# Attention with 32-column value products and 128-column maxima's transposes, without full-array products ahead of the transposed scores

## The chip, the cores and the metric

The kernel runs on one core of a Trainium2 chip. The metric is the device time of one execution, in microseconds. TensorE (PE in the profile) multiplies matrices, VectorE (DVE), ScalarE (ACT) and GpSimd (POOL) do the elementwise work, and SyncE's queue (SP) issues the DMAs.

## What is computed

Two transformer layers over 8 sequences of 512 positions and 128 features. The first layer has attention with 16 heads of 8 features and a feed-forward network on quantized numbers; the second has attention of the same form and eight experts whose outputs are added. Cut to the attention of the second layer, which the first does alike:

```python
q, k, v = map(split_heads, (q, k, v))          # 16 heads of 8
q = q * dh ** (-0.5)
sim = jnp.einsum('bhid,bhjd->bhij', q, k)
sim = jnp.where(causal_mask, mask_value, sim)
m = jnp.max(sim, axis=-1, keepdims=True)
e = jnp.exp(sim - m)
num = jnp.einsum('bhij,bhjd->bhid', e, v)
den = jnp.sum(e, axis=-1, keepdims=True) + eps
out = num / den
```

## The kernel before

The stages follow one another: a projection with the first layer's feed-forward network (`project`, to about 178 us), the first attention (`attend`, to about 585 us), a second projection (to about 720 us), the second attention woven into the experts (`attend_moe`, to about 1560 us) and `finish`.

Attention works on quads of four heads, 32 in a layer. Only the causal blocks are computed. For a quad:

- `scores`, called by `S(g, s)`, s from 0 to 11: queries by keys, from stacks `st` of 36 of the array's rows (line 143). Two heads lie in different halves of the rows. VectorE adds the mask and takes each query's maximum (line 182).
- VectorE negates the maxima into `nm` in two parts (lines 194 and 199), which are 8 columns that lie in 72 a block.
- `maxima_rows(g)`: four transposes of `nm` on TensorE (line 1042, and 1341 in the second attention) turn the negated maxima into rows. ScalarE copies the 8 rows that matter, and a DMA writes them into the stacks (`load_maxima`, SP).
- `keys_by_queries`, called by `T(g, n)`, n from 0 to 5: the scores once more, transposed, with the maxima already subtracted (line 153). T(g, 0) waits for that DMA; each T waits until ScalarE has emptied its pair of banks. ScalarE takes the exponential, GpSimd clears what the mask forbids.
- `values_by_probs`, called by `PV(g, kb)`, kb from 0 to 3: the exponentials by the values (line 172). Each of the four heads gets its own 32 of the bank's partitions. A head's stationary operand has 9 columns of V: 8 of values and one of ones, whose product is the denominator.

In `attend`, `keep_warm` puts two products of a 128 by 128 identity with the 512 columns of the mask (bfloat16) ahead of every T, into the same banks, which T then overwrites (line 161). `attend_moe` has no such products.

The order on TensorE is written out by hand. For quad g in `attend`: the transposes of g; S(g+1, 2); T(g-1, 3); S(g+1, 3); T(g-1, 4); S(g+1, 4) and 5; T(g-1, 5); S(g+1, 6) to 8; T(g, 0); PV(g-1, 0); S(g+1, 9); T(g, 1); PV(g-1, 1); S(g+1, 10); PV(g-1, 2) and 3; S(g+1, 11); T(g, 2); S(g+2, 0) and 1. Then come the transposes of g+1, which wait for VectorE's negations of that quad. Behind the last quad's transposes there are nine T and two rounds of PV.

V holds 9 columns a head for all heads, blocks and sequences, 4608 in all; GpSimd fills it with ones at the start (line 404), and the projections write the values over them (line 578). `nm` is filled with zeros once (line 399).

Of the kernel before, what the change touches and what calls it, by code (L numbers as in the profile page):

```python
# [24 lines left out]
F32R = mybir.dt.float32r  # L25
# [6 lines left out]
B, N, D = 8, 512, 128  # L32
HEADS, HD = 16, 8
EXPERTS = 8
P = 128
NT = N // P
# [6 lines left out]
PLANES, HALVES = 2, 2  # L43
HEADS_A_QUAD = PLANES * HALVES
QUADS_A_BATCH = HEADS // HEADS_A_QUAD
# [4 lines left out]
PLAIN_ROWS, IMAGE_ROWS = MROWS + 2 * HD, MROWS + 3 * HD  # L50
HALF = P // 2
MAXIMA = HEADS_A_QUAD * 2
M_COLS = HALF + MAXIMA
IMAGE_SLOTS = (((0,), (0, 2)), ((1,), (1,)))
RH, LAG = 4, 3
NEG = -1.0e30
# [2 lines left out]
MAGIC = 1.5 * 2.0 ** 20  # L59
TINY = 2.0 ** -126  # L60
VW = 32

START = 2

# [13 lines left out]
def width(kb):  # L78
    return N - P * kb
# [75 lines left out]
    return ins  # L155


def keep_warm(nc, pair, identb, mask):

    for r in range(HALVES):  # L160
        nc.tensor.matmul(pair[:, r, :], identb[:, :], mask[:, :], start=True, stop=True)


def values_by_probs(nc, pv_bank, V, E, g, kb, slots):

    n, col = next((n, col) for n, unit in enumerate(UNITS) for block, col in unit if block == kb)
    w = width(kb)
    for c in range(HEADS_A_QUAD):
        j, r = c // HALVES, c % HALVES
        v = ((g // QUADS_A_BATCH * NT + kb) * HEADS + HEADS_A_QUAD * (g % QUADS_A_BATCH) + c) * (HD + 1)  # L170
        at = EXP_AT[n] + EXP_WIDTH[n] * r + col
        ins = nc.tensor.matmul(pv_bank[VW * c:VW * c + HD + 1, N - w:N], V[:, v:v + HD + 1],  # L172
                               E[:, (PLANES * g + j) % slots, at:at + w], start=kb == 0, stop=kb == NT - 1)
    return ins

# [33 lines left out]
def build(nc, x, wq0, wk0, wv0, bq0, bk0, bv0, wo0, bo0, w_fc, b_fc, w_proj, b_proj,  # L209
          wq1, wk1, wv1, wo1, wg, wu, wd, out):  # L210
    st_d = nc.dram_tensor("stack_d", [B, QUADS_A_BATCH, HALVES * IMAGE_ROWS, PLANES, 2, N], F32, kind="Internal").ap()
    o_d = [nc.dram_tensor(f"o{layer}_d", [B, HEADS, VW, N], F32, kind="Internal").ap() for layer in range(2)]
    fb_d = nc.dram_tensor("fc_bias_parts_d", [PARTS, FFN], BF16, kind="Internal").ap()

    with ExitStack() as keep:
        def sb(name, shape, dt=F32):
            return keep.enter_context(nc.sbuf_tensor(name, shape, dt))

        ident, identb, mask = sb("ident", [P, P]), sb("identb", [P, P], BF16), sb("mask", [P, N], BF16)
        pairs = [keep.enter_context(nc.psum_tensor(f"bank_pair{i}", [P, 2, N], F32)) for i in range(2)]  # L220
        banks = [pairs[i // 2][:, i % 2, :] if i < 4 else keep.enter_context(nc.psum_tensor(f"bank{i}", [P, N], F32)) for i in range(8)]

        V, nm = sb("V", [P, B * NT * HEADS * (HD + 1)]), sb("nm", [P, NT, M_COLS], F32R)
        xs, sel = sb("xs", [P, B * N]), sb("sel", [P, 2, P])
        xT = sb("xT_hi", [P, B * N], F32R), sb("xT_lo", [P, B * N], F32R)
        consts = ident, mask, V, nm
        with ExitStack() as layer:
            outputs = layer.enter_context(nc.sbuf_tensor("at", [P, B, N], F32)), layer.enter_context(nc.sbuf_tensor("den", [P, N], F32))
            at_in = [layer.enter_context(nc.semaphore(f"at_in{i}")) for i in range(2)]
            project(nc, 0, xs, None, ident, identb, mask, sel, banks, V, nm, st_d, None, None, fb_d,  # L230
                    (wq0, wk0, wv0, bq0, bk0, bv0), None, (x, w_fc, b_fc, w_proj, b_proj, bo0))
            attend(nc, pairs, banks, consts, identb, st_d, o_d[0], outputs, at_in)
            project(nc, 1, xs, xT, ident, identb, mask, sel, banks, V, nm, st_d, outputs, at_in, fb_d,
                    (wq1, wk1, wv1, None, None, None), wo0, None)
        acc = sb("acc", [P, B * N])
        attend_moe(nc, xT, acc, (wg, wu, wd), pairs, banks, consts, st_d, o_d[1])
        finish(nc, xs, acc, ident, sel, banks, wo1, o_d[1], out)


def project(nc, layer, xs, xT, ident, identb, mask, sel, banks, V, nm, st_d, outputs, at_in, fb_d, w, wo_in, ffn):  # L240
# [5 lines left out]
    with ExitStack() as ctx:  # L246
# [228 lines left out]
        def _(dve):  # L475
# [98 lines left out]
            def values(b):  # L574
                dve.wait_ge(qkv_ready, START + 3 * b + 3)
                for t in range(NT):
                    heads = V[:, bass.ds((b * NT + t) * HEADS * (HD + 1), HEADS * (HD + 1))].rearrange("p (h d) -> p h d", h=HEADS)
                    ins = nc.vector.tensor_tensor(heads[:, :, 0:HD], V_bank[:, bass.ts(t, D)].rearrange("p (h d) -> p h d", h=HEADS),
                                                  bv[:, :].rearrange("p (h d) -> p h d", h=HEADS), ALU.add)
                ins.then_inc(v_ready, 1)  # L580
# [303 lines left out]
            schedule(pe, before, batch, after)  # L884


def attend(nc, pairs, banks, consts, identb, st_d, o_d, outputs_in, at_in):


    with ExitStack() as ctx:  # L890
        def sb(name, shape, dt=F32):
            return ctx.enter_context(nc.sbuf_tensor("a0_" + name, shape, dt))
# [4 lines left out]
        ident, mask, V, nm = consts  # L897
# [10 lines left out]
        pv_bank = banks[7]  # L908
# [22 lines left out]
        def T_pair(g, n):  # L931
            return pairs[(UNITS_A_QUAD * g + n) % 2]
# [96 lines left out]
        @block.tensor  # L1029
        def _(pe):  # L1030
            def S(g, s):
                j, n, r = s // 6, s // 2 % 3, s % 2
                if s == 0:
                    pe.wait_ge(stack_in[g % STACKS], STACK_LOADS * (g // STACKS + 1))
                if S_place(g, s) >= 3:
                    pe.wait_ge(*consumed(S_place(g, s) - 3))
                scores(nc, S_bank(g, s), st, g % STACKS, n, r, j).then_inc(S_ready, 1)

            def maxima_rows(g):
                pe.wait_ge(nm_ready, g + 1)  # L1040
                for t in range(NT):
                    ins = nc.tensor.transpose(M_bank(g)[0:M_COLS, bass.ts(t, P)], nm[:, t, :].bitcast(F32), ident[:, :])
                ins.then_inc(mT_ready, 1)

            def T(g, n):
                if n == 0:
                    pe.wait_ge(mrow_in, MAX_LOADS * (g + 1))
                if UNITS_A_QUAD * g + n >= 2:
                    pe.wait_ge(exp_done, UNITS_A_QUAD * g + n - 1)
                keep_warm(nc, T_pair(g, n), identb, mask)  # L1050
                keys_by_queries(nc, T_pair(g, n), st, g % STACKS, n % 3, n // 3).then_inc(T_ready, 1)

            def PV(g, kb):
                if kb == 0:
                    pe.wait_ge(masked, UNITS_A_QUAD * (g + 1))
                    if g > 0:
                        pe.wait_ge(O_copied, g)
                ins = values_by_probs(nc, pv_bank, V, E, g, kb, PAIR_SLOTS)
                if kb == NT - 1:
                    ins.then_inc(pv_done, 1)  # L1060

            pe.wait_ge(pv_set, 1)
            for s in range(SCORES):
                S(0, s)
            for g in range(QUADS):
                more = g + 1 < QUADS
                if g == 0:
                    S(1, 0)
                    S(1, 1)
                maxima_rows(g)  # L1070
                if more:
                    S(g + 1, 2)
                if g > 0:
                    T(g - 1, 3)
                if more:
                    S(g + 1, 3)
                if g > 0:
                    T(g - 1, 4)
                if more:
                    S(g + 1, 4)  # L1080
                    S(g + 1, 5)
                if g > 0:
                    T(g - 1, 5)
                if more:
                    S(g + 1, 6)
                    S(g + 1, 7)
                    S(g + 1, 8)
                T(g, 0)
                if g > 0:
                    PV(g - 1, 0)  # L1090
                if more:
                    S(g + 1, 9)
                T(g, 1)
                if g > 0:
                    PV(g - 1, 1)
                if more:
                    S(g + 1, 10)
                if g > 0:
                    PV(g - 1, 2)
                    PV(g - 1, 3)  # L1100
                if more:
                    S(g + 1, 11)
                T(g, 2)
                if g + 2 < QUADS:
                    S(g + 2, 0)
                    S(g + 2, 1)
            for n in range(3, UNITS_A_QUAD):
                T(QUADS - 1, n)
            for kb in range(NT):
                PV(QUADS - 1, kb)  # L1110
# [410 lines left out]
```

## Time and profile before

| what | us |
|---|---|
| median of 2 runs | 1609.08 |
| the runs | 1599.7 and 1618.46 |
| the profiled execution | 1603.46 |
| its span, first to last instruction | 1601.8 |
| PE busy | 1432.8 |
| DVE busy | 1136.1 |
| ACT busy | 787.9 |
| POOL busy | 677.3 |

The profile is of one execution. Its mean granted TensorE clock is 0.922 of full speed; the clock takes two levels, 1.00 (2.4 GHz) and 0.50 (1.2 GHz). A stretch of the timeline is given by its start and end in us from the first instruction. Matmuls overlap in the records: the time from the start of one group to the start of the next is what a group takes, and the duration shown is longer. "PEld" is the load of the stationary operand. "128*9" is the array's rows by columns that a matmul uses, and a product of float32 operands shows as two instructions.

### The profile page before, as it was taken

Reading aid. Unit: us, or ns where it says so; the run is one execution under the profiler, and the core shown is the slowest. Engines: PE = TensorE matmul, PEld = TensorE weight load, DVE = VectorE, ACT = ScalarE, POOL = GpSimd, SP = SyncE. Lnnn points to the kernel's source line nnn. Section 1 sums busy time; section 2 is a strip of 40 time slices with the busy share of each in tenths; the row PEclk is TensorE's granted clock in tenths of the full one; section 3 lists DMA queues with packets and bytes.
Section 4 is the critical chain, followed back from the end, with each engine's and each line's share of the span. In section 5 each row is a group of like instructions: output and inputs, shape, how many; then the busy total and the mean of one; then the engine's idle time right before and its main releaser. Section 6 shows DMA issues by size and latency. Waiting matters only on the chain. (4 is left out here: it accounts for less than half of the span.)

```text
span 1601.8 us, 23490 instructions
## 1 busy us (share of the span) xinstructions
PE 1432.8 (89%) x7944; PEld 820.6 (51%) x7944; DVE 1136.1 (71%) x3279; ACT 787.9 (49%) x1183; POOL 677.3 (42%) x784
## 2 busy tenths in 40 slices
PE   2788699999999965649999999999999999999996
PEld 1444334444444423426665656666666666666654
DVE  4887647677776726738787878777878787878753
ACT  2333235555555531216565656565656565655650
POOL 5554112222222213435455555555555554555440
PEclk9666559999999987859999999999999999999998
DMA  4222313333333212451112111111120211111003
GB/s 126 85 73 73 93 39 76 88 76 90 81 81 88 56 49 68 137 143 42 39 30 57 31 53 35 39 49 39 30 58 30 58 30 39 29 39 35 25 14 114
DMA packets 55333, 97.55 MB, mean 61 GB/s; under 512 B 8999, under 2 KB 19372, under 8 KB 52398
## 3 DMA queue, kind: packets, MB, share of 16 engines
q1 hardware_dynamic: 55214, 96.06, 23.1%
q8 instruction: 63, 1.03, 0.3%
q14 instruction: 56, 0.46, 0.1%
HBM read 51.98 MB, written 41.95 MB: 59 GB/s over the span
## 5 line engine op out<-in xcount | busy, mean ns | idle before, releaser
L206 POOL TENSOR_SCALAR_AFFINE_SELECT a_E<-a_E 128x256 f32<-128x256 f32 (+1 forms) x384 | 188.1, 493 | 566.2 <-ACT a_E L985 319.7
L1185 POOL TENSOR_TENSOR a_h_lo<-a_h,a_h_hi 128x512 fp32r<-128x512 f32 x256 | 329.3, 1286 | 150.7 <-ACT a_h_hi L1232 143.9
L182 DVE CUSTOM_DVE_ANT_0 bank<-bank,mask 128x512 f32<-128x512 f32 (+3 forms) x512 | 242.3, 517 | 125.4 <-PE bank L143 125.1
L1293 DVE SCALAR_TENSOR_TENSOR a_h<-a_h,bank 128x512 f32<-128x512 f32 x256 | 175.7, 686 | 154.0 <-ACT a_h L1228 154.0
L985 ACT ACTIVATE a_E<-bank_pair 128x1024 f32<-128x1024 f32 (+1 forms) x192 | 169.2, 882 | 181.2 <-PE bank_pair L153 181.0
L182 DVE CUSTOM_DVE_ANT_0 bank_pair<-bank_pair,mask 128x512 f32<-128x512 f32 (+3 forms) x512 | 238.2, 517 | 8.2 <-PE bank_pair L143 8.0
L1239 ACT ACTIVATE a_E<-bank_pair 128x1024 f32<-128x1024 f32 (+1 forms) x192 | 169.9, 885 | 136.9 <-PE bank_pair L153 136.7
L1369 PE MATMUL bank<-xT_hi,a_w_hi 128*128 128x512 f32 x512 | 215.3, 421 | 6.9 <-DVE a_h L1293 6.9
L1232 ACT ACTIVATE a_h_hi<-a_h 128x512 fp32r<-128x512 f32 x256 | 160.8, 628 | 118.9 <-DVE a_h L1299 117.2
L1371 PE MATMUL bank<-xT_lo,a_w_hi 128*128 128x512 f32 x512 | 203.8, 398 | 0.0
L1370 PE MATMUL bank<-xT_hi,a_w_lo 128*128 128x512 f32 x512 | 203.2, 397 | 0.0
L1299 DVE TENSOR_TENSOR a_h<-a_h,bank 128x512 f32<-128x512 f32 x256 | 176.1, 688 | 26.7
L153 PE MATMUL bank_pair<-a_st 36*128 36x512 f32 (+3 forms) x1024 | 182.6, 368 | 4.5 <-DMA a_st<-a_ms 4.5
L1228 ACT ACTIVATE a_h<-bank 128x512 f32<-128x512 f32 x256 | 151.4, 591 | 69.6 <-PE bank L1371 66.0
L172 PE MATMUL bank<-a_E,V 128*9 128x512 f32 (+3 forms) x2048 | 170.1, 440 | 1.2 <-POOL a_E L206 1.2
L153 PEld LDWEIGHTS bank_pair<-a_st 36*128 36x128 f32 x1024 | 96.1, 188 | 106.2 <-issue 100.8
L182 DVE DVE_READ_ACCUMULATOR2_ANT a_mx<- 128x1 f32 x1024 | 146.0, 143 | 0.0
L143 PE MATMUL bank<-a_st 36*128 36x512 f32 (+3 forms) x512 | 125.0, 369 | 21.1 <-DVE a_mx L182 12.9
L1369 PEld LDWEIGHTS bank<-xT_hi,a_w_hi 128*128 128x128 f32 x512 | 96.5, 188 | 65.7 <-DVE a_h L1293 28.9
L1380 PE MATMUL bank<-a_h_hi,a_w_hi 128*128 128x512 f32 x256 | 127.0, 496 | 1.6 <-POOL a_h_lo L1185 1.6
L143 PE MATMUL bank_pair<-a_st 36*128 36x512 f32 (+3 forms) x512 | 109.5, 391 | 20.9 <-DMA a_st<-stack_d 17.2
L143 PEld LDWEIGHTS bank<-a_st 36*128 36x128 f32 x512 | 76.5, 200 | 94.4 <-DVE a_mx L182 59.4
(124 smaller groups left out, 1878.5 us busy)
## 6 DMA issues: line engine op xcount, KB each, us to landing
a_st<-stack_d SPq DMA_DIRECT2D x128, 160.0 KB
a_st<-stack_d SPq DMA_DIRECT2D x256, 64.0 KB
o_d<-a_O SPq DMA_DIRECT2D x64, 256.0 KB, 2.4
stack_d<-p_q_k_hi SPq DMA_DIRECT2D x48, 256.0 KB
stack_d<-p_q_k_lo SPq DMA_DIRECT2D x32, 256.0 KB
stack_d<-p_max_rows SPq DMA_DIRECT2D x2, 1024.0 KB, 9.3
a_st<-a_ms SPq DMA_DIRECT2D x128, 16.0 KB
at<-o_d SPq DMA_DIRECT2D x8, 256.0 KB, 3.5
```

Of the source, the lines that this page charges most:

```text
L143: ins = nc.tensor.matmul(bank[:, col:col + w], st[rows, buf, j, 0, bass.ts(t, P)], st[rows, buf, j, 1, 0:w], start=True, stop=True)
L153: ins = nc.tensor.matmul(pair[:, r, col:col + w], st[rows, buf, j, 1, bass.ts(kb, P)], st[rows, buf, j, 0, N - w:N], start=True, stop=True)
L172: ins = nc.tensor.matmul(pv_bank[VW * c:VW * c + HD + 1, N - w:N], V[:, v:v + HD + 1], E[:, (PLANES * g + j) % slots, at:at + w], start=kb ...
L182: ins = nc.vector.tensor_tensor_reduce(part, part, mask[:, N - w:N], 1.0, NEG, ALU.add, ALU.max, mx[:, g % 2, NT - 1 - kb, PLANES * r + j: ...
L206: return nc.gpsimd.affine_select(out=part, in_=part, compare_op=ALU.is_ge, fill=0.0, base=0, pattern=pattern, channel_multiplier=-1)
L1185: nc.gpsimd.tensor_tensor(h_lo[:, q % RH, :], h[:, q % RH, :], h_hi[:, q % RH, :].bitcast(F32), ALU.subtract).then_inc(h_lo_ready, 1)
L1239: nc.scalar.activation(E[:, pair % MOE_SLOTS, at:at + HALVES * w].rearrange("p (r c) -> p r c", r=HALVES), T_banks[:, :, 0:w], ACT.Exp).th ...
L1293: nc.vector.scalar_tensor_tensor(hq, hq, 1.0, g_bank[:, :], ALU.add, ALU.mult).then_inc(silu_ready, 1)
L1299: nc.vector.tensor_tensor(hq, hq, u_bank[:, :], ALU.mult).then_inc(h_ready, 1)
L1369: nc.tensor.matmul(bank[:, :], hi_w, xh, start=True, stop=False)
L1370: nc.tensor.matmul(bank[:, :], lo_w, xh, start=False, stop=False)
L1371: nc.tensor.matmul(bank[:, :], hi_w, xl, start=False, stop=True).then_inc(ready, 1)
```

## The change

V gets 23 columns of padding behind each sequence's values (`VB` a sequence), and `values_by_probs` takes 32 columns from a head's place on: its own 9 and 23 that belong to the heads or blocks behind it. Their products fill the rest of the head's 32 partitions, which nothing reads. `nm` has 128 columns a block instead of 72, so the transposes have 128 columns in both attentions. `keep_warm` and its call in T are taken out.

```diff
-M_COLS = HALF + MAXIMA
+M_COLS = P
 VW = 32
+VB = NT * HEADS * (HD + 1) + VW - HD - 1

-def keep_warm(nc, pair, identb, mask):
-
-    for r in range(HALVES):
-        nc.tensor.matmul(pair[:, r, :], identb[:, :], mask[:, :], start=True, stop=True)
-
 def values_by_probs(nc, pv_bank, V, E, g, kb, slots):
...
-        v = ((g // QUADS_A_BATCH * NT + kb) * HEADS + HEADS_A_QUAD * (g % QUADS_A_BATCH) + c) * (HD + 1)
+        v = VB * (g // QUADS_A_BATCH) + (kb * HEADS + HEADS_A_QUAD * (g % QUADS_A_BATCH) + c) * (HD + 1)
         at = EXP_AT[n] + EXP_WIDTH[n] * r + col
-        ins = nc.tensor.matmul(pv_bank[VW * c:VW * c + HD + 1, N - w:N], V[:, v:v + HD + 1],
+        ins = nc.tensor.matmul(pv_bank[VW * c:VW * (c + 1), N - w:N], V[:, v:v + VW],
                                E[:, (PLANES * g + j) % slots, at:at + w], start=kb == 0, stop=kb == NT - 1)
...
-        V, nm = sb("V", [P, B * NT * HEADS * (HD + 1)]), sb("nm", [P, NT, M_COLS], F32R)
+        V, nm = sb("V", [P, B * VB]), sb("nm", [P, NT, M_COLS], F32R)
...
-            attend(nc, pairs, banks, consts, identb, st_d, o_d[0], outputs, at_in)
+            attend(nc, pairs, banks, consts, st_d, o_d[0], outputs, at_in)
...
-                    heads = V[:, bass.ds((b * NT + t) * HEADS * (HD + 1), HEADS * (HD + 1))].rearrange("p (h d) -> p h d", h=HEADS)
+                    heads = V[:, bass.ds(b * VB + t * HEADS * (HD + 1), HEADS * (HD + 1))].rearrange("p (h d) -> p h d", h=HEADS)
...
             def T(g, n):
...
                     pe.wait_ge(exp_done, UNITS_A_QUAD * g + n - 1)
-                keep_warm(nc, T_pair(g, n), identb, mask)
                 keys_by_queries(nc, T_pair(g, n), st, g % STACKS, n % 3, n // 3).then_inc(T_ready, 1)
```

## Rows read from the trace of the kernel before

**Rows 1.** Page, part 2: granted clock in 40 equal slices, in tenths.
```profile
PEclk9666559999999987859999999999999999999998
```

**Rows 2.** Stretches: start:end, length, busy us (instructions) by engine, clock, DMA share, GB/s.
```profile
200.10:219.95 19.85, 19.85 (x82) 7.59 (x80) 8.41 (x34) 5.87 (x8) 2.95 (x6) 0.50 0.17 31
...
237.05:355.41 118.36, 114.41 (x803) 49.12 (x801) 83.51 (x340) 63.68 (x81) 29.16 (x60) 1.00 0.36 81
...
568.46:581.60 13.14, 11.51 (x78) 4.15 (x78) 0.00 (x0) 9.73 (x13) 4.34 (x9) 1.00 0.13 44
...
720.00:1550.00 830.00, 816.74 (x4394) 521.22 (x4393) 650.09 (x1620) 498.84 (x781) 443.54 (x466) 1.00 0.15 38
```

**Rows 3.** Timeline of PE, a quad at clock 0.50: start, us, line, operands, count.
```profile
200.10 1.07 PE L1042 MATMUL bank<-ident,nm 128*72 128x128 f32 x4
...
201.85 1.03 PE L161 MATMUL bank_pair<-mask,identb 128*128 128x512 bf16 x2
202.82 0.80 PE L153 MATMUL bank_pair<-a_st 36*128 36x512 f32 x2
...
209.28 0.79 PE L153 MATMUL bank_pair<-a_st 36*128 36x512 f32 x2
...
217.55 0.58 PE L143 MATMUL bank<-a_st 36*128 36x256 f32 x1
...
219.96 1.07 PE L1042 MATMUL bank<-ident,nm 128*72 128x128 f32 x4
```

**Rows 4.** Timeline of PE, a quad at clock 1.00.
```profile
355.41 0.63 PE L1042 MATMUL bank<-ident,nm 128*72 128x128 f32 x4
...
356.86 0.60 PE L161 MATMUL bank_pair<-mask,identb 128*128 128x512 bf16 x2
357.39 0.50 PE L153 MATMUL bank_pair<-a_st 36*128 36x512 f32 x2
...
361.19 0.49 PE L153 MATMUL bank_pair<-a_st 36*128 36x512 f32 x2
...
365.83 0.38 PE L143 MATMUL bank<-a_st 36*128 36x256 f32 x1
...
367.23 0.63 PE L1042 MATMUL bank<-ident,nm 128*72 128x128 f32 x4
```

**Rows 5.** Timeline of PE, the last quad; idle before an instruction in brackets.
```profile
568.46 0.63 PE L1042 MATMUL bank<-ident,nm 128*72 128x128 f32 x4 [0.15 <-DVE nm L199]
...
572.73 0.61 PE L161 MATMUL bank_pair<-mask,identb 128*128 128x512 bf16 x2 [0.73 <-DMA a_st<-a_ms]
```

**Rows 6.** Timeline of DVE at clock 0.50: the second negation.
```profile
218.90 0.18 DVE L199 SCALAR_TENSOR_TENSOR nm<-a_mx,nm 128x16 fp32r<-128x16 f32 x1
```

**Rows 7.** Stretches again, by what PE runs and the clock it has.
```profile
178.50:189.00 10.50, 7.38 (x18) 4.58 (x18) 7.75 (x35) 0.00 (x0) 0.00 (x0) 0.50 0.74 155
...
588.30:591.80 3.50, 0.00 (x0) 0.00 (x0) 2.34 (x4) 0.00 (x0) 0.10 (x1) 0.51 0.39 114
...
581.60:585.00 3.40, 2.34 (x32) 0.77 (x32) 0.00 (x0) 0.45 (x2) 0.51 (x2) 1.00 0.00 0
...
205.00:210.00 5.00, 5.00 (x19) 2.35 (x18) 2.88 (x11) 1.62 (x2) 1.22 (x3) 0.50 0.19 45
...
230.00:233.40 3.40, 3.40 (x14) 0.66 (x6) 0.90 (x5) 1.00 (x1) 0.42 (x1) 0.50 0.73 159
```

**Rows 8.** Weight loads by line and shape: count, busy us, mean ns, idle before.
```profile
L153 PEld LDWEIGHTS bank_pair<-a_st 36*128 36x128 f32 x1024 | 96.1, 188 | 106.2 <-issue 100.8 <-DMA a_st<-a_ms 5.3
...
L172 PEld LDWEIGHTS bank<-a_E,V 128*9 128x9 f32 x2048 | 40.7, 90 | 69.3 <-issue 46.8 <-POOL a_E L206 1.4
...
L1042 PEld LDWEIGHTS bank<-ident,nm 128*72 128x72 f32 x128 | 12.4, 120 | 9.0 <-DVE nm L199 8.4 <-issue 0.4
```

**Rows 9.** Timeline of POOL: the fills of the negated maxima and of V.
```profile
2.78 0.34 POOL L399 MEMSET nm<- 128x288 f32 x1
...
7.54 3.93 POOL L404 MEMSET V<- 128x4608 f32 x1
```

More of the change, by code:

```diff
@@ L884, in _, with attend @@
             schedule(pe, before, batch, after)
-def attend(nc, pairs, banks, consts, identb, st_d, o_d, outputs_in, at_in):
+def attend(nc, pairs, banks, consts, st_d, o_d, outputs_in, at_in):
     with ExitStack() as ctx:
```

## The prediction

> **What bounds the kernel now.** I read the views in this order: the page for the granted clock, stretches of the span for the share of each engine by stage, TensorE's timeline over one quad at either clock level, and then the rows that bound the waits.
>
> The page shows in which stages the clock matters [rows 1]. Each of the 40 slices is 40 us. The clock is low up to about 200 us, high through the rest of the first attention stage, uneven in the second projection and high in the attention that runs with the experts. The change touches three lines. Two of them run in both attention stages; the full-array products (line 161) run only in the first. So the first attention is the stage to cost.
>
> There TensorE is the bound at either level: busy 19.85 of 19.85 us in a quad at clock 0.50 and 114.4 of 118.4 us over ten quads at 1.00, where VectorE has 83.5, ScalarE 63.7 and GpSimd 29.2 [rows 2]. A clock of 0.50 is the 1.2 GHz level, 1.00 the 2.4 GHz level. A quad (four heads) goes from one group of maxima's transposes (line 1042) to the next. It takes 219.96 - 200.10 = 19.86 us at 1.2 GHz [rows 3] and 11.82 us at 2.4 GHz [rows 4]; ten of these quads take 118.36 us, 11.84 each [rows 2]. So the stage asks two things of the change: how much PE time leaves a quad, and at which clock the rest then runs.
>
> **What leaves a quad.** Six pairs of full-array products. From the first product of a pair to the transposed scores behind it, it takes 202.82 - 201.85 = 0.97 us at 1.2 GHz [rows 3] and 357.39 - 356.86 = 0.53 us at 2.4 GHz [rows 4]. No other instruction and no DMA moves; no wait is added. The wait on exp_done that stood ahead of a pair now stands ahead of the transposed scores themselves.
>
> I cut the quad in three at either level: transposes to T(g,0), which waits for the maxima's rows to be loaded; T(g,0) to the last scores S(g+1,11); and from there to the next transposes, which wait for VectorE.
>
> At 1.2 GHz [rows 3]:
> - First part: 209.28 - 200.10 = 9.18 us with four pairs; without them 9.18 - 4 x 0.97 = 5.30. The load does not hold this up: a quad whose T(g,0) pair waited for it began the pair 572.73 - 568.46 = 4.27 us after its transposes [rows 5].
> - Second part: 217.55 - 209.28 = 8.27 us with one pair; 7.30 without.
> - Third part: 219.96 - 217.55 = 2.41 us with one pair; 1.44 without. Here VectorE is late next: its second negation ends at 218.90 + 0.18 = 219.08 [rows 6], which is 1.53 us after S(g+1,11). I take 1.57.
> - Sum: 5.30 + 7.30 + 1.57 = 14.17 us, against 19.86 at the same clock, but 2.33 more than the 11.84 of now.
>
> At 2.4 GHz [rows 4]:
> - First part: 361.19 - 355.41 = 5.78 us; less 4 x 0.53 it would be 3.66, but the load comes at 4.27 [rows 5]. I take 4.40.
> - Second part: 365.83 - 361.19 = 4.64 us, 4.11 without its pair.
> - Third part: 1.40 us, all VectorE's chain, so its pair covered nothing and gives nothing.
> - Sum: 9.91 us, 1.93 less than now.
>
> **Which clock it gets.** This decides the sign, and only rows of this trace count [rows 7]. From 178.5 to 189.0 us TensorE runs scores alone (36 of 128 rows of the array each, two side by side) and has 0.50. From 205 to 210 us it is busy 5.00 of 5.00 us with scores, transposed scores and pairs of full products, and still has 0.50. The clock is 1.00 in the ten quads from 237.05 us on [rows 2]; the last stretch at 0.50, 230.0 to 233.4 us, lies in a round of value products. At the end of the stage nothing runs but value products of 9 columns, from 581.6 to 585.0 us, and the clock stays at 1.00; only after TensorE has stood idle is it low, 0.51 from 588.3 to 591.8 us. So value products hold the clock already at 9 columns a head. Widening them to 32 can then add little, and I take nothing for it. What holds the clock between the last value products of one quad and the first of the next is transposes and full products; the scores beside them had 0.50 wherever they ran alone. The change takes the full products out of just that stretch, and 56 more columns in four transposes do not replace four pairs. I take it that the clock falls there in every quad, and rises rarely.
>
> The Trainium skill ("TensorE: Matmul & The Clock Gate", Part 1, on the clock gate) says that sustained matmul activity releases the throttle and idle time brings it back. By that rule a TensorE that never idles stays at 2.4 GHz, and the time would be that of the first rival below. The row from 205 to 210 us speaks against reading it that way: busy all the time, at half clock.
>
> **The sum at 1.2 GHz throughout.** Of the 31 quads between the first transposes and the last, 28 run at 2.4 GHz now (237.05 to 568.46 us [rows 2, 5]): 28 x 2.33 = +65.3. The first three run at 1.2 GHz already, wholly or in part: one gives 19.86 - 14.17 = 5.7, the next (219.96 to 237.05) 17.09 - 14.17 = 2.9, and the very first has three pairs, 2.9: -11.5 together. Behind the last transposes there are nine pairs, -9 x 0.53 = -4.8; the PE time that is left there, 11.51 + 2.34 - 4.8 = 9.1 us [rows 2, 7], grows at the lower clock as a quad's does, from 11.44 - 6 x 0.53 = 8.3 to 14.0 us, by 0.7 of itself: +6.4. Net +1.6. Sum: +55.
>
> **The two widenings.** A weight load takes 90 ns at 9 columns, 120 at 72 and 188 at 128 [rows 8]. From 9 to 32 that is an estimated 11 ns (30 ns over 63 columns), from 72 to 128 some 70. If only the first load of each group is uncovered (four groups of value products and one of transposes), a quad has 4 x 11 + 70 ns = 0.11 us more, 7 us over 64 quads; if the matmul in front covers all, nothing. A quad with the experts is 98% PE (816.7 of 830 us [rows 2]), so nothing else hides it there. I take 2, nearer nothing, because loads run under matmuls throughout: 49.1 us of loads lie within 118.4 us in which PE is busy 114.4 [rows 2].
> The Trainium skill (same page, "LDWEIGHTS (loading the stationary operand)") prices a load by its columns alone, which gives 19 ns more from 9 to 32 and so, were all 32 loads of a quad uncovered, an estimated 0.6 us a quad and 39 us in the sum. The loads here do not scale that way (90 ns at 9 columns, 188 at 128), and the sum above does not use it.
> Filling V with 4792 columns for 4608 and the negated maxima with 512 for 288 adds 4% of 3.93 us and 78% of 0.34 us on GpSimd [rows 9], 0.4 us, at the very start.
>
> **Rises.** Value products run denser without pairs among them, and the one rise in this stage came behind them. I allow one in three quads, each giving back the difference of the third and first parts between the levels, (1.57 + 5.30) - (1.40 + 4.40) = 1.1 us: 10 x 1.1 = -11. With none the time is 1603.5 + 55 + 2.4 = 1661; with them **1650 us**. The sum is made against the profiled execution's own 1603.46 us; the runs shown are 1599.7 and 1618.46, so it lies between them, 0.3% below their median.
>
> **Rivals.**
> 1. The clock stays at 2.4 GHz: wider value products and transposes do count, or a busy engine is enough. For it: value products alone held 1.00. Against it: scores alone never had it. Then 28 x -1.93 = -54, the first three quads -11.5, the end -3 (pairs gone, but value products still wait for the masks), +2.4: 1537 us, faster. It decides from the point where the stretch from the transposes to T(g,0) keeps 1.00.
> 2. The clock rises behind the first value products of every quad and falls in the scores. The first part is then at 1.2 GHz, the second half and half, the third at 2.4: 5.30 + (7.30 + 4.11) / 2 + 1.40 = 12.4 us. For it: the value products, which are in the second part, held 1.00 by themselves. Against it: the quad from 200.10 us had value products and stayed at 0.50 all through [rows 2]. 28 x 0.57 = +16, -11.5, +2.4: 1610 us, no difference. It decides if more than about half of the quads' second parts show 1.00.
> 3. The change does nothing because the pairs filled idle time. Against it: PE is busy 97% of the quad at 2.4 GHz [rows 2]; only the last pair of a quad does so.
>
> **Chances.** Clock mostly low 0.64 (1637 to 1668: from rises in two quads of three to none and uncovered loads), rising in every quad 0.21 (1577 to 1637), high 0.15 (1525 to 1560); the third rival gets nothing. Over 2% is about what a measurement of this kernel can tell from no change; 2% above the runs' median is 1641. Of the first case 0.04 stays within 2%, and 0.01 of the second lies under it. So slower 0.60, same 0.24, faster 0.16. Range 1585 to 1668: it leaves out the high clock and the ends of the others, some 0.2. The likeliest case's own range is 1637 to 1668.
>
> **What would show it.** The clock row at 0.5 to 0.6 from 200 us to the stage's end; 14 us between groups of line 1042; T(g,0) some 5.3 us behind them; the stretch with the experts within 5 us of its length now. If windows around the transposes show 1.00, step "which clock" is wrong; if quads at 0.50 are far from 14.2 us, the cutting of the quad is.

## The result and the profile after

| what | us |
|---|---|
| kernel before, median of 10 runs | 1615.52 (1593.06 to 1620.43) |
| changed kernel, median of 11 runs | 1645.42 (1643.68 to 1652.34) |
| ratio | 1.025, interval 1.0211 to 1.029 |
| profiled execution after, and its span | 1645.03 and 1643.3 |
| mean granted clock, before and after | 0.922 and 0.806 |

The changed kernel is slower by 2.5%, and its time lies 4.6 us from the 1650 that was forecast. A ratio here and below leaves out executions more than 1.5% above the fastest of their kernel; by the medians of all, the change costs 1645.42 / 1615.52 = 1.9%, or 29.9 us. Between the two profiled executions it costs 41.5 us, and it is these that the stretches below compare.

The clock row of the page, 40 slices of the span in tenths, is to be laid beside that of before [rows 1]. That row has 5 in two slices, up to about 240 us, and then rises to 9. After:

```profile
PEclk9666555555555556777999999999999999999997
```

It stays at 5 for the whole first attention and recovers with the second projection. The stretches say where the time went (columns as in [rows 2]: start:end and length, busy us and instructions of PE, PEld, DVE, ACT, POOL, then clock, DMA share, GB/s). The kernel before, cut at its first transposes, the last transposes, the last value product, the first transposes beside the experts and the end of those:

```profile
189.06:568.46 379.40, 367.58 (x2433) 157.37 (x2433) 258.95 (x1054) 193.28 (x243) 88.63 (x182) 0.94 0.31 73
568.46:584.52 16.06, 13.85 (x110) 4.93 (x110) 0.00 (x0) 9.77 (x13) 4.85 (x10) 1.00 0.10 36
584.52:715.06 130.54, 67.45 (x230) 41.98 (x229) 72.26 (x208) 21.12 (x37) 45.49 (x37) 0.70 0.38 113
715.06:1559.57 844.51, 829.62 (x4462) 528.89 (x4460) 656.60 (x1630) 503.54 (x788) 447.84 (x469) 1.00 0.15 38
```

The changed kernel, cut at the same places:

```profile
190.34:610.37 420.03, 404.06 (x2067) 225.69 (x2067) 251.89 (x1054) 187.08 (x243) 88.34 (x183) 0.50 0.29 66
610.37:629.57 19.20, 14.32 (x92) 5.81 (x92) 0.00 (x0) 8.96 (x12) 4.66 (x10) 0.59 0.09 30
629.57:757.66 128.09, 65.75 (x228) 40.63 (x229) 72.52 (x208) 21.12 (x37) 45.51 (x37) 0.71 0.38 113
757.66:1600.70 843.04, 830.63 (x4462) 535.18 (x4460) 656.62 (x1630) 503.18 (x788) 448.00 (x469) 1.00 0.16 38
```

TensorE has 366 instructions less in the first stretch (2433 to 2067), and takes 40.6 us more, because its clock is 0.50 rather than 0.94. The end of that stage adds 3.1 us. The other stages give 2.4 and 1.5 us back, and the start takes 1.3 more. With 0.4 us behind the experts that is the whole +41.5 us between the two spans.

One quad at the low clock, from TensorE's timeline of the changed kernel (start, us, line, operands, count; idle before in brackets), to be laid beside [rows 3]:

```profile
295.22 1.12 PE L1037 MATMUL bank<-ident,nm 128*128 128x128 f32 x4 [0.36 <-DVE nm L194]
296.27 0.69 PE L144 MATMUL bank<-a_st 36*128 36x384 f32 x1
296.28 0.79 PE L154 MATMUL bank_pair<-a_st 36*128 36x512 f32 x1
...
300.05 0.83 PE L154 MATMUL bank_pair<-a_st 36*128 36x512 f32 x2
300.81 1.93 PE L167 MATMUL bank<-a_E,V 128*32 128x512 f32 x8
302.68 0.69 PE L144 MATMUL bank<-a_st 36*128 36x384 f32 x1
302.68 0.69 PE L154 MATMUL bank_pair<-a_st 36*128 36x384 f32 x1
...
307.32 0.58 PE L144 MATMUL bank<-a_st 36*128 36x256 f32 x1
307.32 0.79 PE L154 MATMUL bank_pair<-a_st 36*128 36x256 f32 x2
...
308.90 0.48 PE L1037 MATMUL bank<-ident,nm 128*128 128x128 f32 x1 [0.36 <-DVE nm L194]
```

The quad takes 308.90 - 295.22 = 13.68 us: 4.83 to T(g,0) at 300.05, 7.27 to S(g+1,11) at 307.32, and 1.58 to the next transposes. A score and a transposed score now start together (296.27 and 296.28; 302.68 and 302.68). In the kernel before a pair of full products stood between them [rows 3].

### The profile page after: what moved, and what is told of

It is laid out like the page before. It is cut to its first block and busy times, and to the rows that moved or that the text cites. A ratio compares the mean times of both kernels' runs of the same rounds, so it can differ in the third digit from the quotient of the medians.

```text
span 1643.3 us, 22722 instructions
## 1 busy us (share of the span) xinstructions
PE 1469.5 (89%) x7560; PEld 894.7 (54%) x7560; DVE 1129.2 (69%) x3279; ACT 780.5 (47%) x1183; POOL 677.4 (41%) x784
## 5 line engine op out<-in xcount | busy, mean ns | idle before, releaser
L154 PE MATMUL bank_pair<-a_st 36*128 36x512 f32 (+3 forms) x1024 | 256.0, 445 | 9.0 <-DMA a_st<-a_ms 3.5
L980 ACT ACTIVATE a_E<-bank_pair 128x1024 f32<-128x1024 f32 (+1 forms) x192 | 162.1, 882 | 195.8 <-PE bank_pair L154 195.6
L167 PE MATMUL bank<-a_E,V 128*32 128x512 f32 (+3 forms) x2048 | 239.7, 590 | 1.6 <-POOL a_E L201 1.6
L1233 ACT ACTIVATE a_E<-bank_pair 128x1024 f32<-128x1024 f32 (+1 forms) x192 | 169.7, 884 | 134.0 <-PE bank_pair L154 133.8
L144 PEld LDWEIGHTS bank<-a_st 36*128 36x128 f32 x512 | 130.6, 307 | 126.4 <-DVE a_mx L177 96.9
L144 PE MATMUL bank<-a_st 36*128 36x512 f32 (+3 forms) x512 | 188.5, 548 | 10.6 <-DMA a_st<-stack_d 8.6
L154 PEld LDWEIGHTS bank_pair<-a_st 36*128 36x128 f32 x1024 | 157.9, 247 | 36.2 <-ACT a_E L980 16.6
L144 PE MATMUL bank_pair<-a_st 36*128 36x512 f32 (+3 forms) x512 | 109.5, 390 | 20.9 <-DMA a_st<-stack_d 17.3
```

The lines of the kernel that those rows point to most:

```text
L144: ins = nc.tensor.matmul(bank[:, col:col + w], st[rows, buf, j, 0, bass.ts(t, P)], st[rows, buf, j, 1, 0:w], start=True, stop=True)
L154: ins = nc.tensor.matmul(pair[:, r, col:col + w], st[rows, buf, j, 1, bass.ts(kb, P)], st[rows, buf, j, 0, N - w:N], start=True, stop=True)
L167: ins = nc.tensor.matmul(pv_bank[VW * c:VW * (c + 1), N - w:N], V[:, v:v + VW], E[:, (PLANES * g + j) % slots, at:at + w], start=kb == 0, ...
L1233: nc.scalar.activation(E[:, pair % MOE_SLOTS, at:at + HALVES * w].rearrange("p (r c) -> p r c", r=HALVES), T_banks[:, :, 0:w], ACT.Exp).th ...
```

## Experiments

The theory: in the first attention the full-array products keep the clock at 2.4 GHz, by the rows of the array that they use, and the 32 and 128 columns of the stationary operands do nothing for it. The rivals: the columns do count (then the widenings can stand in for products); or a busy engine is enough; or the wide loads themselves cost the time. The first four kernels tell these apart. The others ask which of the products are needed, and whether a kernel that beats both can be had.

### The two halves of the change, alone

**e1.** The two widenings, with all pairs kept:

```diff
-M_COLS = HALF + MAXIMA
+M_COLS = P
+VB = NT * HEADS * (HD + 1) + VW - HD - 1
...
-        ins = nc.tensor.matmul(pv_bank[VW * c:VW * c + HD + 1, N - w:N], V[:, v:v + HD + 1],
+        ins = nc.tensor.matmul(pv_bank[VW * c:VW * (c + 1), N - w:N], V[:, v:v + VW],
```

> The change with the pairs of full-array products left in: only the two widenings. Theory A (the pairs hold the clock, the widenings touch neither clock nor time): the kernel before, 1600 to 1620 us, clock 1.00 in the attention's quads of 11.8 us. Rival B (the widenings cost time of their own, a longer weight load uncovered in each group): 7 us or more above it, with the attention beside the experts longer. Rival C (32 columns of values raise the clock): the first rise comes sooner than 233 us and the time falls by up to 16 us, what the first three quads lose at 1.2 GHz.

Measured: 1611.7 us over 10 runs, before 1606.41; ratio 1.0033 [1.0001, 1.0065]. Two stretches of its profile, from the first rise of the clock to the last transposes of the stage, and the attention with the experts:

```profile
254.94:579.78 324.84, 314.73 (x2196) 139.66 (x2195) 226.85 (x926) 173.03 (x218) 79.46 (x163) 1.00 0.34 78
...
725.01:1566.64 841.63, 829.82 (x4462) 533.80 (x4460) 656.23 (x1630) 503.55 (x788) 448.24 (x469) 1.00 0.15 38
```

With pairs the clock holds as before, and a quad takes 11.89 us against 11.84 [rows 2]. The stretch with the experts is no longer than before (841.63 and 844.51 us). So the widenings alone cost a third of a per cent, at most two thirds, and part of that may be where the clock first rose: at 254.94 us here, between 230 and 237 us in the kernel before [rows 2, 7]; the two were not told apart.

**e2.** The pairs alone out, nothing widened:

```diff
-                keep_warm(nc, T_pair(g, n), identb, mask)
```

> The kernel before with the pairs taken out and nothing widened. Theory A: within 5 us of the changed kernel (1645 us), clock 0.50 from the first attention's start to its end, 13.7 us a quad. Rival C (32 columns do support the clock): nothing lower than the changed kernel's clock is possible, so no difference in the clock either; it would show only as a difference of time. Rival B (longer weight loads cost): 5 to 15 us under the changed kernel.

Measured: 1637.95 us (1634.71 to 1639.87, 4 runs), ratio 1.0207 [1.0173, 1.0241]. The stretch between its first and last transposes:

```profile
189.41:603.17 413.76, 397.48 (x2067) 210.23 (x2067) 251.60 (x1054) 187.10 (x243) 88.45 (x183) 0.51 0.28 67
```

This is the clock of the full change with nothing widened, and most of its loss. Taking the pairs out is what lowers the clock; the widenings neither caused that nor kept it away. Two short rises stood in this stage, from 318.3 to 321.7 us and from about 602 us on for some 3 us, at the last transposes. A quad takes 13.50 us here and 13.68 in the full change: 31 x 0.18 = 5.6 us of the 7.5 between the medians, at the low clock. So the clock is as theory A had it, and the time as rival B had it (5 to 15 us under the changed kernel).

**e10.** e2 with the values widened as in e1, the transposes left at 72 columns:

```diff
 M_COLS = HALF + MAXIMA
+VB = NT * HEADS * (HD + 1) + VW - HD - 1
...
-                keep_warm(nc, T_pair(g, n), identb, mask)
```

> The kernel before with the pairs taken out and only the values widened to 32 columns; the maxima's transposes stay at 72. It lies between e2_products_out (1638 us, 13.50 us a quad) and the changed kernel (1645 us, 13.68). If the longer loads of the value products are what the widening costs at the lower clock, it is at 1643 to 1645 us and 13.6 us a quad or more; if the transposes are, at 1638 to 1640 and 13.50 to 13.55.

Measured: 1644.86 us (1642.46 to 1647.32, 4 runs), ratio 1.0241 [1.0194, 1.0288], and 13.63 us a quad. So 0.13 of the 0.18 us come from the values and 0.05 from the transposes. The weight loads by line and shape (count, busy us and mean ns of one, idle time before), in e2:

```profile
L172 PEld LDWEIGHTS bank<-a_E,V 128*9 128x9 f32 x2048 | 44.4, 98 | 92.4 <-issue 71.3 <-POOL a_E L206 14.1
...
L1042 PEld LDWEIGHTS bank<-ident,nm 128*72 128x72 f32 x128 | 17.5, 162 | 29.6 <-DVE nm L199 27.7
```

and in the full change:

```profile
L167 PEld LDWEIGHTS bank<-a_E,V 128*32 128x32 f32 x2048 | 59.4, 129 | 87.3 <-issue 67.3 <-POOL a_E L201 14.5
...
L1037 PEld LDWEIGHTS bank<-ident,nm 128*128 128x128 f32 x128 | 22.9, 217 | 27.7 <-DVE nm L194 27.7
```

A load of values takes 31 ns more at 32 columns than at 9, and one of the transposes' 55 ns more at 128 than at 72. The first is a mean over both attentions, and so over both levels of the clock; the transposes of these lines are those of the first attention, nearly all at 0.50. With the pairs kept, and most of both attentions at 1.00, e1 has

```profile
L173 PEld LDWEIGHTS bank<-a_E,V 128*32 128x32 f32 x2048 | 51.3, 110 | 65.8 <-issue 46.4 <-POOL a_E L207 1.4
...
L1043 PEld LDWEIGHTS bank<-ident,nm 128*128 128x128 f32 x128 | 14.6, 150 | 9.0 <-DVE nm L200 8.1 <-issue 0.9
```

against 90 and 120 ns in the kernel before [rows 8], 20 and 30 ns more. From 200 to 600 us, at 0.50, a load of values takes 105 ns in e2 and 149 in the full change, 44 more. A quad has 32 loads of values; were all of them uncovered there, 32 x 44 ns = 1.4 us would show, and 0.13 does. Most of it is hidden.

### Rows or columns of the array

Both kernels keep every pair, of the same count and the same 512 moving columns, and both use 72 x 128 of the array's cells. Only the side that is cut differs.

**e3.** Products of 128 rows and 72 columns:

```diff
-        nc.tensor.matmul(pair[:, r, :], identb[:, :], mask[:, :], start=True, stop=True)
+        nc.tensor.matmul(pair[0:M_COLS, r, :], identb[:, 0:M_COLS], mask[:, :], start=True, stop=True)
```

> The kernel before with 72 columns of the identity in the pairs instead of 128; the rows of the array (128) and the 512 columns that stream through stay. What they write is overwritten as before. Theory A in the form that rows count and stationary columns do not: as before, about 1605 us, clock 1.00 in the quads. Rival (the stationary columns in use count, which is what the widenings would need): the clock falls in the scores and may never rise; at 0.50 throughout the 28 quads take 19.9 us for 11.8, about 1830 us.

**e4.** Products of 72 rows and 128 columns:

```diff
-        nc.tensor.matmul(pair[:, r, :], identb[:, :], mask[:, :], start=True, stop=True)
+        nc.tensor.matmul(pair[:, r, :], identb[0:M_COLS, :], mask[0:M_COLS, :], start=True, stop=True)
```

> The kernel before with 72 rows of the identity and the mask in the pairs instead of 128; all 128 stationary columns and the 512 streamed columns stay, so the pairs take as long at a given clock. What they write is overwritten as before. Theory A in the form that rows count: the clock falls, for much or all of the stage, up to 19.9 us a quad and about 1830 us. Rival (columns count, or only that the array is busy): as before, about 1605 us and clock 1.00.

Measured: e3 1620.91 us, e4 1817.37 us, one run each, before 1606.41 (1599.25 to 1615.79). In e3, the stretch up to the first rise of the clock, and from there to the last transposes:

```profile
189.70:274.48 84.78, 84.16 (x318) 35.17 (x318) 40.56 (x164) 26.57 (x33) 12.26 (x25) 0.50 0.18 40
274.48:587.74 313.26, 302.91 (x2116) 134.05 (x2115) 218.22 (x890) 166.55 (x210) 76.76 (x157) 1.00 0.32 77
```

In e4, the whole stretch between the first and the last transposes:

```profile
188.78:776.90 588.12, 583.43 (x2432) 225.37 (x2432) 259.75 (x1054) 193.36 (x243) 89.86 (x182) 0.53 0.20 47
```

With 72 columns the clock still rises and then holds to the end of the stage, at 11.91 us a quad; that it rises only at 274 us fits a run 5 us longer than the longest of the kernel before. With 72 rows it is 0.53 in the mean, 0.50 but for rises of some 3 us, though TensorE is busy 583 of 588 us, and the median quad takes 19.11 us: nearly the pairs' full price at the low clock [rows 3], and little back for it. In these two runs the level follows the rows that the products use and not their columns. That fits what the widenings did, which add columns to operands of 128 rows: no higher clock in the full change than in e2. And a busy engine isn't enough.

### Which products are needed, and when

In the kernel before the clock rises once, some quads into the stage, and each quad ahead of it costs 19.86 - 11.84 = 8 us [rows 2, 3]. Where it rises differs (before 233 us in one profile, e1 254.9, e3 274.5). The next kernels bring products to the start of the stage.

**e5.** The kernel before, with 20 products at the start of the stage, one or two behind each score of the first quad, and thirteen around the first transposes:

```diff
-def keep_warm(nc, pair, identb, mask):
+def keep_warm(nc, pair, identb, mask, count=HALVES):
-    for r in range(HALVES):
-        nc.tensor.matmul(pair[:, r, :], identb[:, :], mask[:, :], start=True, stop=True)
+    for r in range(count):
+        nc.tensor.matmul(pair[:, r % HALVES, :], identb[:, :], mask[:, :], start=True, stop=True)
...
+            def early(count):
+                keep_warm(nc, T_pair(0, 0), identb, mask, count)
             pe.wait_ge(pv_set, 1)
+            early(20)
             for s in range(SCORES):
                 S(0, s)
+                early(1 + s % 2)
...
```

> The kernel before with more full-array products, all at the start of the first attention: 20 while TensorE waits for the first stacks (it sat idle 8.1 us there), one or two behind each score of the first quad, 13 around the first transposes. All that they write is overwritten. Theory A (rows times busy time raise the clock, the pairs then hold it): the clock is 1.00 from about 180 us on, the first three quads take 11.8 us or less, and the time falls by the 16 us that they lose at 1.2 GHz: about 1588 us, with a smaller spread. Rival (the rise at 233 us came from value products, which are needed for it): no earlier rise, 1605 us, or 2 to 3 us more for the delay of the first scores.

Measured: 1593.64 us (1586.55 to 1615.43, 10 runs), before 1610.45; ratio 0.9943 [0.9896, 0.999]. The profiled execution was the longest of the ten. Three stretches of it, of which the first begins with the burst:

```profile
180.00:203.80 23.80, 22.39 (x99) 9.94 (x99) 18.64 (x73) 3.82 (x5) 1.44 (x3) 1.00 0.37 73
203.80:258.40 54.60, 53.93 (x225) 20.75 (x226) 22.60 (x94) 17.43 (x21) 8.48 (x17) 0.50 0.19 45
258.40:579.30 320.90, 305.66 (x2138) 133.09 (x2166) 226.12 (x922) 172.04 (x217) 79.01 (x162) 1.00 0.34 78
```

The burst gives the scores a clock of 1.00, where they have 0.50 without it [rows 7]. The clock is lost again at 203.8 us, behind the first quad, which has no value products (there is no quad before it whose values could run), and comes back 55 us later. So this execution gains nothing. The other nine lie between 1586.55 and 1601.69 us, five of them under 1592, with a mean granted clock of 0.929 to 0.940 against 0.922 here: by that they lost the clock for less time, or not at all, and came near the 1588 us of theory A. No profile shows one of them.

**e6.** e5 with pairs ahead of T3, T4, T5 and T0 alone. The pair ahead of T(g,2) is all hidden behind VectorE, and the prediction took it to give nothing:

```diff
+PRODUCTS = [2, 0, 0, 2, 2, 2]
...
-                keep_warm(nc, T_pair(g, n), identb, mask)
+                keep_warm(nc, T_pair(g, n), identb, mask, PRODUCTS[n])
```

> As e5_early, with the steady pairs only ahead of T(g,3), T(g,4), T(g,5) and T(g,0), that is between the transposes and the first value products; none ahead of T(g,1) and T(g,2), among the value products. Theory A (value products hold the clock by themselves, the scores need the pairs): clock 1.00, a quad of 11.84 - 0.53 = 11.3 us (T(g,2)'s pair was hidden behind VectorE), 1572 us. Rival (the pairs among the value products hold the clock too): the clock falls, quads of 17 to 18 us, about 1780 us.

Measured: 1728.49 us (1714.54 and 1742.43), a miss of some 150 us; the rival came nearer, with quads of 16.4 and 17.7 us in turn. In the profile the clock was lost in the first quad as in e5, came back at 231.8 us, was lost again at 248.9 us and then rose for some 3 us in every second quad only. The stretch in which it still stood at 1.00, the last part of that stretch, and what followed:

```profile
231.80:248.90 17.10, 15.34 (x126) 7.50 (x124) 12.65 (x52) 8.63 (x12) 3.97 (x8) 1.00 0.34 75
245.26:248.86 3.60, 2.72 (x20) 1.67 (x17) 3.00 (x12) 1.20 (x3) 0.42 (x1) 1.00 0.28 65
248.90:706.97 458.07, 436.86 (x2015) 181.92 (x2039) 222.19 (x910) 171.11 (x215) 79.47 (x162) 0.55 0.23 55
```

TensorE's timeline of that last part shows what it did ahead of the loss:

```profile
245.26 0.38 PE L144 MATMUL bank<-a_st 36*128 36x256 f32 x1
...
246.64 0.63 PE L1043 MATMUL bank<-ident,nm 128*72 128x128 f32 x4 [0.65 <-DVE nm L200]
...
248.00 0.38 PE L162 MATMUL bank_pair<-mask,identb 128*128 128x512 bf16 x1 [0.16 <-issue]
```

From the end of the value products (245.3 us) to the next full product (248.0 us) there are scores of 36 rows, 0.65 us of waiting for VectorE and four short transposes. So the products that cost nothing stood just ahead of the place where the clock is lost. This kernel leaves out the pair ahead of T(g,1) too, and does not tell the two apart.

**e7.** The other half: pairs ahead of T1 and T2 alone.

```diff
-PRODUCTS = [2, 0, 0, 2, 2, 2]
+PRODUCTS = [0, 2, 2, 0, 0, 0]
```

> As e5_early, with the steady pairs only ahead of T(g,1) and T(g,2), among the value products; none between the transposes and the first value products. Theory A: the clock falls in the scores of one of the first quads and stays low, quads of 13.5 + 0.97 + 0.84 = 15.3 us, about 1690 us, more than with no pairs at all. Rival (only the mean activity over a quad counts, wherever the products stand): clock 1.00 and quads of about 10.4 us, 1545 us.

Measured: 1681.01 us, one run. Between its first and last transposes the clock alternates and is 0.61 in the mean:

```profile
193.71:639.18 445.47, 425.02 (x2170) 194.67 (x2198) 250.53 (x1052) 186.81 (x243) 88.62 (x182) 0.61 0.27 62
```

So the stretch of scores behind the transposes, where four of the six pairs stood, can't go uncovered either. Both kernels are slower than e2, which has no such products in its quads at all: some products without the clock are worse than none.

**e8.** Seven products a quad, spread over both stretches:

```diff
-PRODUCTS = [0, 2, 2, 0, 0, 0]
+PRODUCTS = [1, 0, 2, 1, 2, 1]
```

> As e5_early, with seven products a quad instead of twelve: one ahead of T(g,3), two ahead of T(g,4), one ahead of T(g,5), one ahead of T(g,0), none ahead of T(g,1), two ahead of T(g,2), where they are hidden behind VectorE's negations. Theory A: clock 1.00 and M to T(g,0) of about 5.1 us (the load of the maxima bounds it at 4.3 to 4.4), so 5.1 + 4.1 + 1.4 = 10.6 us a quad, about 1550 us, faster than both kernels. Rival (too little for the clock): it falls, quads of about 16 us, 1720 us.

Measured: 1597.32 us (1563.94 to 1632.77, 4 runs), before 1610.45. The profile from the loss in the first quad on, and from the rise to the end of the stage's quads:

```profile
199.80:251.00 51.20, 50.05 (x221) 22.17 (x223) 25.47 (x104) 18.82 (x24) 9.55 (x19) 0.50 0.21 48
251.00:541.90 290.90, 275.67 (x2002) 133.04 (x2030) 226.09 (x922) 169.12 (x217) 78.77 (x162) 1.00 0.37 86
```

In this execution seven products with a pair ahead of T2 hold the clock over 290 us, where eight without one lost it (e6). A quad takes 10.72 us. The first quad is uncovered as in e5. Two of the four executions (1617.23 and 1632.77 us) are longer than the median before, so the kernel as a whole is not shown to be faster.

**e9.** e8, with more products in the first quad, in the places where later quads run value products:

```diff
+FIRST = [4, 6, 4]
...
-                keep_warm(nc, T_pair(g, n), identb, mask, PRODUCTS[n])
+                keep_warm(nc, T_pair(g, n), identb, mask, FIRST[n] if g == 0 and n < 3 else PRODUCTS[n])
```

> As e8_fewer (whose clock rose at 179.4 us, fell at 199.9 in the first quad, which has no value products yet, and came back at 251), with four, six and four products ahead of the first quad's T(0,0), T(0,1) and T(0,2). Theory A (the fall came from that quad's light second half): the clock stays 1.00 from about 180 us on, every quad takes 10.7 us, the first attention's transposes span about 335 us, and the time is about 1560 us with a spread under 1%. Rival (what falls is chance, by the moment at which the stage starts): the clock still falls in the first quads and the runs spread from 1560 to 1635 as those of e8_fewer.

Measured: median 1587.28 us of 6 runs from 1553.33 to 1608.55, before 1607.26. The ratio, 0.9676 [0.962, 0.9732], rests on two of the six; by the medians it is 0.988. The spread is near the rival's, though not where it put the fall. The profiled execution took 1583.23 us:

```profile
179.20:441.90 262.70, 249.78 (x1747) 119.94 (x1769) 203.81 (x829) 142.45 (x182) 66.20 (x136) 1.00 0.37 87
...
441.95:503.30 61.35, 60.35 (x272) 25.91 (x274) 29.36 (x120) 22.80 (x29) 10.98 (x22) 0.50 0.26 63
```

The first quad now keeps the clock, as it should if it had been lost there for want of such products. Over 20 quads later it is lost for 61 us, and again from 541 us on, in the last quad: seven products a quad are not always enough.

**e11.** e9 with one product more ahead of T2 and of T3, nine a quad:

```diff
-PRODUCTS = [1, 0, 2, 1, 2, 1]
+PRODUCTS = [1, 0, 3, 2, 2, 1]
```

> As e9_fewer_held (clock 1.00 from 179 us, lost at 441.9 us and for 61 us, with no change in the order of work at that place), with nine products a quad instead of seven: a second one ahead of T(g,3) and a third ahead of T(g,2), on either side of the transposes, which is where e9_fewer_held and e6_early_scores lost the clock. Theory A (the stretch around the transposes had too little of the array's rows busy, by a little): the clock stays 1.00 to the stage's end, quads take 11.0 to 11.2 us, and the time is about 1565 us with a spread under 1%, faster than both kernels. Rival (the fall comes by chance whatever stands there): some runs still fall, 1565 to 1610 us.

Measured: **1571.11 us** (1566.40 to 1573.77, 6 runs), before 1612.39; ratio 0.9801 [0.9747, 0.9855]. It is faster than both kernels. By how much is less sure: the interval lies on both sides of 2%, and the medians differ by 2.6%. The clock row of its page, and the stretch that holds the stage's quads:

```profile
PEclk9765799999999967779999999999999999999998
```

```profile
192.00:545.00 353.00, 335.14 (x2376) 158.18 (x2408) 258.25 (x1054) 195.82 (x250) 90.62 (x187) 1.00 0.33 79
```

The clock is 1.00 from the first scores through all 31 quads, up to 541 us, 5 us behind the last transposes, where it falls for some 3 us. A quad takes 11.14 us. From the first transposes to the last it is 343.8 us, against 379.4 in the kernel before: 28 x 0.7 = 20 us from shorter quads (11.14 for 11.84) and the other 16 from the first three, which before ran wholly or in part at the low clock. Its runs lie within 7.4 us of each other, those of before within 32 us on the same chip.

## Why the prediction was right

**Which stage, which part.** Right. The loss is in the first attention, and it is the pairs' removal that makes it (e2: 1.0207 of 1.025).

**Which clock.** Right, and for the reason given, as far as that went: transposes and scores do not hold 2.4 GHz without the pairs. e1, e3 and e4 make it firmer than the prediction could. The widenings changed the clock neither with pairs (e1) nor without (e2 beside the full change), and the columns of the products are not what counts. The first rival (1537 us) asked that "wider value products and transposes do count, or a busy engine is enough"; the stretch from the transposes to T(g,0), where it was to be decided, has 0.50 in every quad. The second (1610 us) asked for 1.00 in more than about half of the second parts, and none has it.
The Trainium skill ("TensorE: Matmul & The Clock Gate", Part 1, on the clock gate) lets sustained activity release the throttle. Read as busy time, these runs speak against that: TensorE is busy 404 of 420 us at 0.50 after the change, and 583 of 588 us at 0.53 in e4.
One reading was put more firmly than its rows allow: that value products hold the clock by themselves rested on 2.34 us of them at the end of the stage [rows 7]. The changed kernel ends that stage with the same group at 32 columns, and the clock is 0.50 all through it:

```profile
625.07:629.56 4.49, 4.49 (x32) 1.38 (x32) 0.00 (x0) 0.00 (x0) 0.00 (x0) 0.50 0.00 0
```

What supports it better is e11, which has no products ahead of T(g,1), among the value products, and 1.00 in every quad.

**A quad at 1.2 GHz.** Forecast 14.17 us as 5.30 + 7.30 + 1.57, measured 13.68 as 4.83 + 7.27 + 1.58. The second and third parts were right to a few hundredths. The step that failed is the first part, "9.18 - 4 x 0.97": it took scores and transposed scores to follow each other as before, once the pairs are gone. They start together instead, in the changed kernel and in e2, where no pair stands between them as in [rows 3]. That their heads lie in different halves of the array's rows would allow it; that this is the reason was only argued. The load of the maxima's rows then comes near: in two of the 28 quads T(g,0) waited for it, as in this row of the changed kernel's timeline, and those quads took 14.0 and 14.2 us.

```profile
519.48 0.80 PE L154 MATMUL bank_pair<-a_st 36*128 36x512 f32 x2 [0.28 <-DMA a_st<-a_ms]
```

**Rises.** The step "one in three quads" failed: the clock is 0.50 all through, and the term is 0 rather than -11.

**These two errors cancel, which is luck.** For the 28 quads the sum had 65.3 - 11 = +54. The measured stretches are 383.8 us from the fourth transposes of the stage to its last, after, and 331.4 before: +52.4. The quad was 0.49 us too long in the forecast, 28 x 0.49 = 14 us, and the rises gave back 11 that never came. The total is closer than its terms. Against the profiled execution of before, which the sum was made on, the forecast was +46.5 us and the measured +41.5; by the medians of all executions, which were longer before (1615.52 us) than the profiled one, it is +29.9.

**The other terms.** First three quads: forecast -11.5, measured 36.2 - 48.0 = -11.8. End of the stage: forecast +1.6, measured +3.1. Widenings: forecast +2, taken for the stage with the experts too. That stage shows none of it (-1.5 us); at the low clock they cost 5.6 us, since 31 x 0.18 us of a quad is not hidden. The price of a load's extra columns was mis-sized in both terms: from 9 to 32 columns estimated 11 ns, measured 20 mostly at 1.00 and 44 at 0.50; from 72 to 128 estimated 70, measured 30 mostly at 1.00 and 55 at 0.50.
The Trainium skill ("TensorE: Matmul & The Clock Gate", "LDWEIGHTS (loading the stationary operand)"), which prices a load by columns alone, gave 19 for the first of these steps; the 20 ns mostly at 1.00 agree with it, the 44 at 0.50 do not.

**The pair that gives nothing.** The prediction said that the last pair of a quad "covered nothing and gives nothing". For its own time that holds. For the clock the runs speak against it, without showing it alone: e6 left out this pair and the one ahead of T(g,1) and lost the clock behind them, while e8, e9 and e11, with none ahead of T(g,1) and two or three ahead of T(g,2), held it for 23 quads or more in a row.

**What stays open.** Why e9's clock fell after more than 20 quads that held it wasn't settled. Nor was e1's remaining +0.33% split between its wide loads and the place of its first rise. No run takes out the pair ahead of T(g,2) alone, and e3, e4 and e7 are single runs.

## What to carry to other kernels

Before products that only keep the clock are taken out, ask what else uses as many of the array's rows in that stretch, and lay the clock row against the timeline there: a busy engine isn't the measure. Such filler is cheapest where TensorE waits anyway, and in e6, which left it out there, the clock was lost next to that place; with three there, and more at the start of the stage, nine products a quad did more than twelve (1571 us against 1612). The wider stationary operands did not stand in for it here.

## What the runs showed of the hardware

- Products with the same count of cells in use held 1.00 from 274 us on with 128 rows and 72 columns (e3, 1620.91 us), and not with 72 rows and 128 columns (e4, 0.53 and 1817.37 us).
- Without full-array products between them, scores and transposed scores of 36 rows start together, which shortened a quad's first part to 4.83 us where 5.30 was worked out.
- Filler that didn't hold the clock was worse than none: 1728 us (e6) and 1681 us (e7), against 1638 us (e2).
- The first rise of the clock in this stage stood at 233, 255 and 274 us in the profiles of three kernels with pairs (before, e1, e3), and each quad ahead of it costs 8 us. That it moves between executions of one kernel would explain the 32 us between those of the kernel before, but with one profile of each kernel that is not shown. With a start that holds the clock and nine products a quad the runs lie within 7.4 us (e11).
- A load of values takes 90 ns at 9 columns and 110 at 32 with most of it at 1.00 (before, e1), 105 and 149 at 0.50 (e2 and the full change, 200 to 600 us).
